# Attention stage of a two-stage kernel: zero products taken out of the last quads' TensorE order, those ahead of the first transposes paced

### Which function is being tuned?

```python
x = x + attn(layernorm(x))                       # stage 1
x = x + layers(layernorm(x))                     # stage 2, x6

# in attn, by head:
s = einsum('bhnd,bhmd->bhnm', Q, K) * scale      # causal
lam = s_masked.max(-1) + 1.0
for _ in range(4):
    d = maximum(lam[..., None] - s, EPS)
    w = where(mask, 1 / d, 0); f = w.sum(-1) - 1
    lam = lam + f / where(mask, 1 / d**2, 0).sum(-1)
p = where(mask, 1 / maximum(lam[..., None] - s, EPS), 0)
o = einsum('bhnm,bhmd->bhnd', p / p.sum(-1, keepdims=True), V)
```

### Which lines change?

All `fill` steps after the last quad's first scores are taken out of TensorE's list; those of the earlier steps stay, as do the zero products behind the list. Ahead of the first transposes 22 zero products stand instead of 28, and then two after each of the norm's eight steps.

```diff
-    score.3.2.0 score.3.2.1 lam.0 final.0.0 final.0.1 final.0.2 weigh.0.0 lam.1 fillD.1.15 weigh.0.1 fillD.1.29
-    fillM.11.15.53 fillM.11.15.54 fillM.11.15.55 final.1.0 fillM.11.8 fillM.11.15.57 fillM.11.15.58 fillM.11.15.59
-    final.1.1 fillM.11.12 weigh.0.2 final.1.2 fillM.11.3 turn.0 fillM.11.3 lam.2 weigh.1.0 fillD.2.14 weigh.1.1
-    weigh.1.2 fillD.2.4 final.2.0 fillM.12.20 final.2.1 turn.1 final.2.2 fillM.12.2 lam.3 weigh.2.0 final.3.0
-    weigh.2.1 weigh.2.2 fillM.13.1 final.3.1 turn.2 final.3.2 fillM.13.3 weigh.3.0 fillM.13.2 weigh.3.1 fillM.13.6
-    weigh.3.2 fillM.13.4 turn.3
+    score.3.2.0 score.3.2.1 lam.0 final.0.0 final.0.1 final.0.2 weigh.0.0 lam.1 weigh.0.1 final.1.0 final.1.1
+    weigh.0.2 final.1.2 turn.0 lam.2 weigh.1.0 weigh.1.1 weigh.1.2 final.2.0 final.2.1 turn.1 final.2.2 lam.3
+    weigh.2.0 final.3.0 weigh.2.1 weigh.2.2 final.3.1 turn.2 final.3.2 weigh.3.0 weigh.3.1 weigh.3.2 turn.3
...
             pe.wait_ge(stilled, 1)
-            keep_busy(pe, handoff.still, psO, 28)
+            keep_busy(pe, handoff.still, psO, 22)
+            for step in range(SUMS, FIXED + 1):
+                pe.wait_ge(s_ln[0], step)
+                keep_busy(pe, handoff.still, psO, 2)
             pe.wait_ge(ident_in, 16)
             turn_h()
```

### Where does the old version spend its time?

The page is one execution under the profiler, slowest core; times in us unless marked ns, Lnnn a source line. Parts: engine busy times, 40 slices in busy tenths (PEclk is TensorE's granted clock), DMA queues, the critical chain, the costliest instruction groups (busy, mean ns, idle before and its releaser), DMA issues.

```text
span 659.8 us, 20297 instructions; the slowest of 8 cores (652.5 to 659.8 us)
## 1 busy us (share of the span) xinstructions
PE 546.4 (83%) x8332; PEld 389.3 (59%) x8332; DVE 491.8 (75%) x1003; ACT 470.9 (71%) x769; POOL 370.3 (56%) x251
## 2 busy tenths in 40 slices
PE   8826031229888899999999999999999999999996
PEld 4413020107544668676867676777777676767675
DVE  3899999997462876767686768787778768676853
ACT  3699999995874456676858575857686866758563
POOL 1379999896650746464545537372727354545520
PEclk8865555558989999999999999999999999999999
DMA  8100000000000482707371564438351927073520
GB/s 221 47 0 0 0 2 0 0 0 1 1 1 1 133 216 52 176 13 189 126 177 43 135 189 104 115 100 225 89 131 37 233 78 193 6 170 83 127 71 16
DMA packets 37755, 57.79 MB, mean 88 GB/s; under 512 B 3808, under 2 KB 30944, under 8 KB 36384
## 3 DMA queue, kind: packets, MB, share of 16 engines
q1 hardware_dynamic: 37664, 56.49, 33.4%
HBM read 19.26 MB, written 0.26 MB: 30 GB/s over the span
## 4 chain that ended last, share of the span: by engine, by line
PE 54%; DMA 5%; issue 3%; DVE 2%; POOL 1%; ACT 1%; SPq 1%; POOLq 0%; DVEq 0%; ACTq 0%
PE pb L1063 12%; PE pb L1129 7%; PE pb L1080 6%; PE pb L1100 5%; PE pb L1072 5%; PE pb L1141 5%; PE pb L1165 4%; DMA vr<-v 3%; PE pb L1110 3%; PE pb L1186 2%; PE pb L1146 2%; PE pb L1091 1%; PE pb L1155 1%; POOL m L1372 1%; PE pb L1161 1%
## 5 line engine op out<-in xcount | busy, mean ns | idle before, releaser
L1378 POOL TENSOR_TENSOR pr<-pr,rsum 128x512 f32<-128x512 f32 x48 | 49.5, 1042 | 158.2 <-DVE rsum L1458 158.2
L322 POOL TENSOR_TENSOR W<-W 128x1280 f32<-128x1280 f32 x49 | 112.5, 2319 | 31.6 <-ACT W L586 31.6
L1411 DVE TENSOR_TENSOR m<-pb,tab 128x1024 f32<-128x1024 f32 x96 | 111.8, 1217 | 24.5 <-ACT sq L1244 23.9
L586 ACT ACTIVATE W<-S,lam 128x512 f32<-128x512 f32 (+3 forms) x256 | 118.1, 549 | 1.6 <-DVE lam L720 1.0
L1372 POOL TENSOR_TENSOR m<-m 128x1024 f32<-128x1024 f32 x48 | 112.2, 2358 | 2.9 <-DVE m L1411 2.9
L727 DVE BATCH_NORM_STATS2 stats<-W 128x6 f32<-128x512 f32 (+3 forms) x256 | 103.3, 477 | 11.2 <-ACT W L592 7.1
L1430 DVE SCALAR_TENSOR_TENSOR nf<-pb,m 128x1024 f32<-128x1024 f32 x48 | 58.7, 1222 | 39.1 <-POOL m L1372 15.6
L1366 POOL TENSOR_TENSOR sqs<-sq 128x512 f32<-128x512 f32 x48 | 61.2, 1275 | 38.2 <-ACT sq L1244 38.1
L1244 ACT ACTIVATE sq<-pb 128x1024 f32<-128x1024 f32 x48 | 49.3, 1028 | 30.1 <-PE pb L1063 30.1
L1249 ACT ACTIVATE pb<-pb,cst 128x512 f32<-128x512 f32 x48 | 31.7, 661 | 39.3 <-PE pb L1080 39.3
L1100 PEld LDWEIGHTS pb<-qkn 64*32 64x32 f32 x3072 | 44.9, 107 | 24.2 <-issue 24.2
(11 more groups left out here) (158 smaller groups left out, 1145.9 us busy)
## 6 DMA issues: line engine op xcount, KB each, us to landing
qkn<-nf SPq DMA_DIRECT2D x96, 256.0 KB, 3.9
vr<-v SPq DMA_DIRECT2D x12, 768.0 KB, 6.1
wqkv_sb<-wqkv SPq DMA_DIRECT2D x12, 384.0 KB, 6.3
wqkv_odd<-wqkv SPq DMA_DIRECT2D x12, 384.0 KB, 5.9
wo_sb<-wod SPq DMA_DIRECT2D x6, 512.0 KB, 4.5
vr<-v SPq DMA_DIRECT2D x18, 128.0 KB, 6.5
w_sb<-w1d SPq DMA_DIRECT2D x6, 341.0 KB, 6.3
rope<-consts SPq DMA_DIRECT2D x1, 1536.0 KB, 12.8
```

Of the source, the lines that this page charges most:

```text
L322: engine.tensor_tensor(w, w, w, ALU.mult).then_inc(square_due(i, h)[0], 1)
L586: ins = nc.scalar.activation(W[:, i % WRING, h, c], S[:, q % SRING, h, c], ACT.Abs_reciprocal_sqrt, bias=lam[:, q, m:m + 1])
L1378: nc.gpsimd.tensor_tensor(x, x, rsum[:, g % 2, :].unsqueeze(2).broadcast_to([P, 8, 2 * WIN]), ALU.mult)\
L1411: nc.vector.tensor_tensor(out[:, g % 2, :, :].rearrange("p b n -> p (b n)"), bank(f"qk{g}"), tab[:, n % 2, kind, :, :, :].rearrange("p b a ...
```

### What were the times without the change?

| what | value |
|---|---|
| time, median of 3 runs | 659.38 us (658.45 to 660.62) |
| time of the profiled execution | 661.6 us |
| span of its slowest core | 659.8 us |
| busy: TensorE, VectorE, ScalarE, GpSimd | 83%, 75%, 71%, 56% |
| TensorE's granted clock, 33 to 115 us | 0.52 of full |
| the same, 140 to 150 us / 155 to 175 us / 185 to 190 us | 0.50 / 1.00 / 0.74 |
| scores of quad 1's first part: banks freed, made, read | 149.03, 162.13, 163.06 us |
| norm's last step in stage 1, its first transposes | 7.28 us, 8.30 us |
| last transposes of stage 1, first product of stage 2 | 212.58 us, 214.40 us |

### Did it help?

The edit cost 4.7% of the run time.

| what | before | after |
|---|---|---|
| time, median of 4 runs each | 659.68 us (658.45 to 660.62) | 690.38 us (686.05 to 694.82) |
| ratio to before | | 1.0467 (95%: 1.0395 to 1.0539) |
| spans of the eight cores, profiled execution | 652.5 to 659.8 us | 665.3 to 693.0 us |
| second stage starts (ScalarE's table load), eight cores | 210.3 to 214.2 us | 202.1 to 205.2 us |
| second stage lasts, eight cores | 441.6 to 445.6 us | 462.3 to 489.4 us |

The change made the kernel 4.7% slower. The stage that it edits became 8 us shorter on the mean of the cores (10.6 us on core 5, the one profiled); the second stage, whose code it doesn't touch, became 17 to 44 us longer, core by core.

A forecast was written before the change was run, and what follows sets the result against it. From 150 us to the attention stage's end, a chain between ScalarE's roots and TensorE's final scores was taken to bound the kernel, TensorE only by queued zero products. 659.4 - 10.5 + 2.5 - 0.5 = 650.9 us; predicted 651, range 645.5 to 656.5.

The forecast's parts named there:

- all 7.43 us would go: First stage's attention tail: ScalarE's root of quad 1's first part waits 7.43 us behind queued zero products; removing them saves it whole.
- 10.5 us gained: Attention tail from 150 us: the 7.43 us wait goes whole, plus about 3 us of the other waits.
- 2.5 us for the lower clock: Attention tail: TensorE stays longer at 1.2 GHz without zero products, slowing chain work; 5 us if it never rose.
- 0.5 us gained at the start: Kernel start: paced zero products reach the norm's end, so first projections, 1.64 us against 1.06 us later, may run at full clock.
- The clock rises about halfway through the tail: First stage's tail: quads 2 and 3 keep TensorE nearly unbroken, so its clock rises about halfway, limiting the cost to 2.5 us.
- 659.4 - 10.5 + 2.5 - 0.5 = 650.9: Whole kernel: time before, less waits removed, plus lower clock's cost, less the start's gain, gives 650.9 us.
- The way to the other side: Clock low through the whole tail (5 us) and into the second stage up to 250 us (8 us more): 662 us; slower 0.08.

### Why was the prediction wrong?

The main cause of the 30.7 us lost: the change took 426 instructions out of TensorE's stream, and that moved the edges of the 256-instruction blocks in which the stream is loaded to a worse place in all twelve passes of the second stage. There TensorE stops in its weighings (the products of attention weights with values, L1129) with nothing to wait for but its next instructions, and the clock falls behind the stops. With 170 instructions, satisfied semaphore waits, put back into the changed kernel, and nothing else, the second stage took 442 to 445 us instead of 462 to 489, and the kernel 649.38 and 653.67 us in its undisturbed executions (no core with a lowered clock), beside 659.21 and 661.40 us of the kernel before (two executions each, no interval). With 86 such instructions added to the kernel before, it got the same stops (second stage 476 to 480 us on undisturbed cores instead of 442 to 446). With 256, one whole block, added to the changed kernel, the loss stayed (475 to 487 us on undisturbed cores).

The steps, one by one:

- *Zero products, not inputs, held up quad 1's first final scores, and all 7.43 us would go.* Right: ScalarE reads those scores at 153.46 instead of 163.06 us, without idle time.
- *10.5 us gained less 2.5 us for the lower clock, and 0.5 us gained at the start.* Right as a sum: predicted 8.5 us, measured 8.2 us on the mean of the eight cores (second stage begins at 203.8 instead of 211.9 us). On the profiled core it is 10.6 us, of which 0.83 us is an earlier landing of the input, which is luck; 9.6 us stand already at the roots of quad 1's first part, and what lies behind them brought 1.0 us. The cost of the clock was not measured apart from the waits.
- *The clock rises about halfway through the tail.* Right: granted 0.50 until 180 us, 0.76 from 180 to 185, then full. The tail's zero products were not needed to enter the second stage at 2.4 GHz.
- *659.4 - 10.5 + 2.5 - 0.5 = 650.9.* This is the step that failed: the sum lets the second stage run as it did, only sooner. It puts at nothing, without a reason, what 426 fewer instructions do to the rest of the stream. On the profiled core the second stage went from 445.4 to 489.2 us.
- *The way to the other side: a clock that stays low into the second stage, 662 us* (its terms add up to 661.4). Wrong in its mechanism. The clock was full from 185 us to the first stop at 236.9 us; it fell behind the stops, not ahead of them.

How the loss adds up on that core: of 43.8 us, 19.3 us are stops inside the weighings, in the profile's word "issue", idle time in which TensorE waited for no operand, semaphore or buffer. Another 20.8 us are longer projections and weighings, by the half clock behind the stops: eight projection products (L1063) that take 1.89 to 1.99 us at full clock took 3.54 us after the longest stop, where 0.66 of full clock was granted from 390 to 400 us. The 3.2 us more ahead of the feed-forward's first products (5.1 us of "issue" instead of 1.9) have another cause, which stays open: no instruction packet starts in the 4.9 us before their ends, and with the 170 instructions put back they stand at 4.8 us on one core.

Why the place matters: a weighing, 128 products and 128 weight loads, is 256 instructions and takes 2.07 us, and TensorE needs at least 2.3 us from the start of a block's packet to the block's first instruction. After the change the edge lies behind 104 to 115 of the weighing's products, so the block that ends there holds 208 to 230 of its instructions; before, it lay behind 20 to 31 products and held 40 to 62. Counted back by 256 instructions in the traces of the profiled core, that block lasts 3.7 to 5.2 us after, and 5.8 to 6.8 us before. The packet of the next block starts 0.9 to 7.0 us behind that block's beginning after, and 2.4 to 5.1 us before (medians 3.6 and 3.4). Where this and the 2.3 us or more behind it are together longer than the block, TensorE stops. The shorter block, more than a later packet, makes the difference; in the two passes after that have no stop the packet started 0.9 us behind. These times are read from the traces, under the reading that the packet ahead of a stop holds the block behind it.

The Trainium skill, "Runtime: NRT & Kernel Launch", section "Instruction fetch mechanics", says that instructions come in blocks of 16 KiB, 256 instructions, and that the cost of crossing an edge is mostly hidden. The trace agrees on the block (65 packets of 16,384 bytes, and stops that come at one remainder modulo 256) and differs on the cost: up to 3.98 us at one edge.

The Trainium skill, "TensorE: Matmul & The Clock Gate", section "HAM oscillation — how this bites in real kernels", tells of a kernel whose waits for transfers throttle the clock over and over. The trace agrees that idle time does so: behind eight of the ten stops, those of 1.74 to 3.98 us, TensorE is granted half clock (1.2 GHz) for 3.4 or 6.8 us each, 41 us in all on the profiled core; before, it had full clock (2.4 GHz) from 188 to 656 us.

Left open: why some packets start so late. The longest stops (3.98, 3.17 and 2.78 us) have theirs 0.3 to 1.6 us after TensorE had already stopped, and the DMA engines were full up to the stop (a DMA share of 1.02 from 380 to 390 us, ahead of the longest). Whether other transfers delay the packet wasn't tried, nor was any position of the edges but these two.

### What carries over to other kernels?

When instructions are taken out of or put into a long unrolled stream, count them: their number modulo 256 moves every block edge behind them, and dense runs of short instructions may pay at new edges, far from the edit. If a change does what it should where it acts and the time goes the other way, look for "issue" idle time inside unchanged dense groups, and for instruction packets at its ends; some satisfied waits in an idle stretch, up to the old count modulo 256, tell in one run whether position is the cause. Here 170 instructions did, and 256 did not help.

### What did the runs show of the hardware that had not been expected?

- TensorE can run out of instructions in straight-line code: on one core of the changed kernel 22.0 us in ten stops of 1.09 to 3.98 us inside weighings, each ending 2.3 to 2.9 us behind the start of a packet of 16,384 bytes of instructions.
- Where it stops is set by the count of instructions: in the kernel before, in the changed one, and in it with 170 or 256 instructions added, core 5's stops of over 0.8 us inside weighings all come at one remainder modulo 256 of the instructions that its trace holds.
- The next block is not loaded far ahead: for the ten stops, its packet started 2.5 to 7.0 us after TensorE had begun the block before.
- The same program's loss differs by core in one execution, from 17 to 44 us: 12.4 us of "issue" inside the weighings on core 7 against 22.8 us on core 5.
- 170 instructions that do nothing, in a stretch of 25.27 us in which TensorE idles, took over 30 us off the changed kernel's time (686 to 695 us without them, 649.38 and 653.67 us with them, on another chip). The stretch stayed at 25.27 us.
